# Linear attention half of the first stage: chunks of 64 tokens in 64x64 tiles instead of chunks of 128

### What is the reference?

```python
def step(SK_state, inp):
    q, kk, vk = inp
    ok = jnp.einsum('bhni,bhnj->bhnij', kk, vk)
    SK = jnp.cumsum(ok, axis=2) + SK_state[:, :, None]
    norm = jnp.sqrt(jnp.sum(SK * SK, axis=(-2, -1), keepdims=True)) + 1e-08
    SKn = SK / norm
    y = jnp.einsum('bhni,bhnji->bhnj', q, SKn)
    return (SK[:, :, -1], y)
...
Qn = _chunked(Q, KK, VK)          # scan of step over chunks, state starts at 8 * eye
Qr, Kr = _rotary(Qn), _rotary(K)
scores = jnp.einsum('bhqd,bhkd->bhqk', Qr, Kr) * scale   # then causal mask, softmax, times V, times w_out
```

### What was edited?

The linear half works in chunks of 64 tokens. In each chunk of 128, `half` 0 and 1 are the two halves, on the partitions `rows(half)`:

- L0 and L1 become one step L (L488 of the changed kernel): 16 matmuls of 64 rows x 64 columns, moving 2 x 64 columns. Both heads' scores for all 512 tokens fit a0 and a1. L stands where L0 stood; `lin` has half the size, and DVE multiplies twice instead of four times (L710).
- St has 8 more matmuls (L509): the increment of the first half of each chunk, 64 rows x 64 columns, moving 64. DVE adds them in one more operation of 4 x 64 elements (L724), so that `state` holds one state for each chunk of 64.
- Yi (L520) has 16 matmuls of 64 rows x 64 columns, moving 128, and stands between W0 and W1. It ends with a semaphore `y_intra`, for which Ys waits.
- Ys (L532) has 16 matmuls of the same rows and columns as before, moving 128 instead of 256.
- `yz` has another order (bank = half), so ACT's and DVE's accesses to it are in runs of 64.

```diff
-    SLOT = ("P0 T3 S0 P1 W3 inv P2 S1 L0 outs T0 P3 weights T1 St L1 Xn S2 W0 W1 Yi Ys T2 S3 W2 inc").split()
-    LEAD = "X P0 P1 P2 L0 P3 L1 Xn St Yi Ys inc".split()
+    SLOT = ("P0 T3 S0 P1 W3 inv P2 S1 L outs T0 P3 weights T1 St Xn S2 W0 Yi W1 Ys T2 S3 W2 inc").split()
+    LEAD = "X P0 P1 P2 L P3 Xn St Yi Ys inc".split()
     ACT = "P0 T3 S0 P1 inv P2 S1 T0 P3 T1 S2 Ys T2 S3".split()
-    DVE = "W3 S0 inv S1 L0 outs P3 weights St L1 S2 Ys S3 inc rot scale".split()
+    DVE = "W3 S0 inv S1 L outs P3 weights St S2 Ys S3 inc rot scale".split()
...
-        state = sb("state", [P, TILES, HD])
-        lin = [sb(f"lin{h}", [P, TILES, 2, P]) for h in range(2)]
+        state = sb("state", [P, TILES, 2, HD])
+        lin = [sb(f"lin{h}", [P, TILES, 2, HD]) for h in range(2)]
...
-        yz = ps_a[:].rearrange("p b (c a n) -> p (b c) a n", c=2, a=2)
+        yz = ps_a[:].rearrange("p s (c a n) -> p s c a n", c=TILES, a=2)
+
+        def by_half(tokens):
+
+            return tokens[:].rearrange("p (c s n) -> p s c n", c=TILES, s=2)
...
-                    elif step in ("L0", "L1"):
-
-                        half = int(step[1])
-                        if half == 0:
-                            ready("a0", "P0")
-                            ready("a1", "P0")
+                    elif step == "L":
+
                         for h in range(2):
-                            free(f"a{h}")
-                        for c in (2 * half, 2 * half + 1):
-                            for h in range(2):
-                                t = nc.tensor.matmul(ps[f"a{h}"][:, (c % 2) * 2 * P:(c % 2 + 1) * 2 * P],
-                                                     qv[rows(h), c, 1, :],
-                                                     qv[rows(h), c, :, :].rearrange("p a n -> p (a n)"),
-                                                     start=True, stop=True)
-                                if c % 2:
-                                    t.then_inc(filled[f"a{h}"], 1)
+                            ready(f"a{h}", "P0")
+                        for bank in ("a0", "a1"):
+                            free(bank)
+                        for c in range(TILES):
+                            for half in range(2):
+                                for h in range(2):
+                                    t = nc.tensor.matmul(ps[f"a{h}"][rows(half), c * P:(c + 1) * P]
+                                                         .rearrange("p (a n) -> p a n", a=2),
+                                                         qv[rows(h), c, 1, rows(half)], qv[rows(h), c, :, rows(half)],
+                                                         start=True, stop=True)
+                                    if c == TILES - 1 and half == 1:
+                                        t.then_inc(filled[f"a{h}"], 1)
                     elif step == "St":
...
+                        for c in range(TILES):
+                            at = (TILES - 1 + c) * HD
+                            for h in range(2):
+                                t = nc.tensor.matmul(ps["a2"][rows(h), at:at + HD],
+                                                     tokens[rows(0), c, 2 * P + h * HD:2 * P + (h + 1) * HD],
+                                                     tokens[rows(0), c, h * HD:(h + 1) * HD], start=True, stop=True)
                         t.then_inc(filled["a2"], 1)
                     elif step == "Yi":
 
-                        for half in ("L0", "L1"):
-                            for h in range(2):
-                                ready(f"a{h}", half)
-                        for c in range(TILES):
-                            for h in range(2):
-                                nc.tensor.matmul(yz[rows(h), c, :, :], tokens[:, c, h * HD:(h + 1) * HD],
-                                                 lin[h][:, c, :, :], start=c % 2 == 0, stop=False, skip_group_check=True)
+                        for half in range(2):
+                            ready(f"a{half}", "P3")
+                        for c in range(TILES):
+                            for half in range(2):
+                                for h in range(2):
+                                    t = nc.tensor.matmul(yz[rows(h), half, c, :, :],
+                                                         tokens[rows(half), c, h * HD:(h + 1) * HD],
+                                                         lin[h][rows(half), c, :, :], start=c == 0, stop=False,
+                                                         skip_group_check=True)
+                        t.then_inc(s["y_intra"], 1)
                     elif step == "Ys":
                         ready("a2", "St")
+                        wait(pe, "y_intra", slot, 1)
                         pe.nop(nofuse=True)
-                        for c in range(TILES):
-                            for h in range(2):
-                                t = nc.tensor.matmul(yz[rows(h), c, :, :], state[rows(h), c, :], qv[rows(h), c, :, :],
-                                                     start=False, stop=c % 2 == 1, skip_group_check=True)
-                            if c % 2:
-                                t.then_inc(filled[f"a{c // 2}"], 1)
+                        for half in range(2):
+                            for c in range(TILES):
+                                for h in range(2):
+                                    t = nc.tensor.matmul(yz[rows(h), half, c, :, :], state[rows(h), c, half, :],
+                                                         qv[rows(h), c, :, rows(half)], start=False, stop=c == TILES - 1,
+                                                         skip_group_check=True)
+                            t.then_inc(filled[f"a{half}"], 1)
...
-                    elif step in ("L0", "L1"):
-                        half = int(step[1])
+                    elif step == "L":
                         for h in range(2):
                             full(f"a{h}")
                             nc.vector.tensor_tensor(
-                                lin[h][:, 2 * half:2 * half + 2, :, :].rearrange("p c a n -> p c (a n)"),
-                                ps[f"a{h}"].rearrange("p (c n) -> p c n", c=2),
-                                mem["lin_mask"][:].unsqueeze(1).broadcast_to([P, 2, 2 * P]),
+                                lin[h][:].rearrange("p c a n -> p c (a n)"),
+                                ps[f"a{h}"].rearrange("p (c n) -> p c n", c=TILES),
+                                mem["lin_mask"][:].unsqueeze(1).broadcast_to([P, TILES, P]),
                                 ALU.mult).then_inc(emptied[f"a{h}"], 1)
                     elif step == "St":
                         full("a2")
                         for c in range(TILES - 1):
...
+                        wait(dve, "statec", slot, TILES - 1)
+                        nc.vector.tensor_tensor(state[:, :, 1, :],
+                                                ps["a2"][:, (TILES - 1) * HD:(2 * TILES - 1) * HD]
+                                                .rearrange("p (c n) -> p c n", c=TILES),
+                                                state[:, :, 0, :], ALU.add).then_inc(emptied["a2"], 1)
...
-                        nc.vector.tensor_tensor(zk[:].rearrange("p (c n) -> p c n", c=TILES), yz[:, :, 1, :],
-                                                kkT[:].rearrange("p (c n) -> p c n", c=TILES),
+                        nc.vector.tensor_tensor(by_half(zk), yz[:, :, :, 1, :], by_half(kkT),
                                                 ALU.mult).then_inc(emptied["a1"], 1)
```

More of the change, by code:

```diff
@@ L299, in attention_block @@
         EVENTS = dict(xcopy=2, k_swapped=32, k_cosd=1, k_sind=1, keys=1, y_swapped=32, y_parts=2, query=1, zk=1, zk_sums=1,
-                      statec=2, pows=1, n8=1, scales=1, negs=4, shifts=4, inv=1, wide=1)
+                      statec=3, pows=1, n8=1, y_intra=1, scales=1, negs=4, shifts=4, inv=1, wide=1)
         PHASE = {n: "mix" if n in ("negs", "shifts") else "out" if n in ("inv", "wide") else "in" for n in EVENTS}
@@ L424, in _ @@
                     pe.sem_inc(filled[k], 1)
+                begin(pe, "y_intra")
                 def weights_in(hp, slot):
@@ L498, in body @@
                             for h in range(2):
-                                t = nc.tensor.matmul(ps["a2"][rows(h), c * HD:(c + 1) * HD],
-                                                     tokens[:, c, 2 * P + h * HD:2 * P + (h + 1) * HD],
-                                                     tokens[:, c, h * HD:(h + 1) * HD], start=True, stop=True)
+                                nc.tensor.matmul(ps["a2"][rows(h), c * HD:(c + 1) * HD],
+                                                 tokens[:, c, 2 * P + h * HD:2 * P + (h + 1) * HD],
+                                                 tokens[:, c, h * HD:(h + 1) * HD], start=True, stop=True)
@@ L640, in body @@
                         full("a1")
```

(15 more changed lines are left out.)

2 lines of the change are left out of this document (1 added, 1 removed).

### What did one profiled run look like?

The page is one execution under the profiler, slowest core; times in us unless marked ns, Lnnn a source line. Parts: engine busy times, 40 slices in busy tenths (PEclk is TensorE's granted clock), DMA queues, the critical chain, the costliest instruction groups (busy, mean ns, idle before and its releaser), DMA issues. The chain is left out here.

```text
span 3717.0 us, 106102 instructions
## 1 busy us (share of the span) xinstructions
PE 3420.2 (92%) x43480; PEld 2611.4 (70%) x43480; DVE 2662.9 (72%) x6886; ACT 1684.2 (45%) x3438; POOL 901.7 (24%) x781
## 2 busy tenths in 40 slices
PE   4999999999999999799949999999999999977998
PEld 2777777777777777688836777767677777756887
DVE  3666666666666666688867888888788887857887
ACT  1555555555555555433324444444444444423332
POOL 3323332223323322100002223322332233320000
PEclk9999999999999999899979999999999999988999
DMA  2000000000000000000000000000000000000000
GB/s 89 28 27 28 25 28 28 24 30 26 28 27 28 24 24 24 7 1 0 0 15 17 3 17 3 3 17 3 17 3 3 17 3 3 3 2 1 1 1 23
DMA packets 38391, 60.20 MB, mean 16 GB/s; under 512 B 6960, under 2 KB 16688, under 8 KB 37552
## 3 DMA queue, kind: packets, MB, share of 16 engines
q1 hardware_dynamic: 37936, 53.78, 4.2%
HBM read 18.10 MB, written 2.10 MB: 5 GB/s over the span
## 5 line engine op out<-in xcount | busy, mean ns | idle before, releaser
L663 ACT ACTIVATE a_prob<-a_s,a_shift,a_scale 128x128 f32<-128x128 f32 (+3 forms) x512 | 312.2, 614 | 526.2 <-DVE a_shift L746 526.2
L1548 ACT ACTIVATE ffn_silu<-ffn_ps_g 128x512 f32<-128x512 f32 x272 | 161.3, 599 | 383.7 <-PE ffn_ps_g L1498 371.1
L1491 PEld LDWEIGHTS ffn_ps_y<-moe_down,ffn_hidden 128*128 128x128 f32 x2176 | 282.1, 191 | 41.5 <-issue 20.0
L1491 PE MATMUL ffn_ps_y<-moe_down,ffn_hidden 128*128 128x128 f32 x2176 | 288.1, 275 | 17.4 <-DVE ffn_acc L1652 17.4
L946 POOL TENSOR_TENSOR t_rstd<-t_var_eps,minus_half 128x4 f32<-128x4 f32 x96 | 97.6, 1017 | 792.0 <-DVE t_var_eps L1261 792.0
L1199 ACT COPY t_num<-t_n 128x512 f32<-128x512 f32 x96 | 56.3, 586 | 491.9 <-PE t_n L1007 491.4
L1652 DVE SCALAR_TENSOR_TENSOR ffn_acc<-ffn_ps_y,ffn_combine,ffn_acc 128x128 f32<-128x128 f32 x960 | 269.8, 345 | 7.5
L1664 DVE TENSOR_TENSOR ffn_hidden<-ffn_silu,ffn_ps_u 128x512 f32<-128x512 f32 x272 | 185.5, 684 | 108.7 <-ACT ffn_silu L1548 74.5
L1337 DVE TENSOR_TENSOR t_mixed<-t_s,upto 128x512 f32<-128x512 f32 x384 | 238.4, 684 | 15.7 <-PE t_s L983 13.8
L408 POOL TENSOR_TENSOR a_k_sin<-a_k_swap,sin_swap 128x512 f32<-128x512 f32 x64 | 81.4, 1272 | 669.9 <-DMA a_k_swap<-a_k_own 669.9
L983 PE MATMUL t_s<-t_phi_q,t_kz 32*128 32x64 f32 x6144 | 210.0, 277 | 31.1 <-DVE t_hid L1368 16.5
(11 more groups left out here) (210 smaller groups left out, 8501.1 us busy)
## 6 DMA issues: line engine op xcount, KB each, us to landing
a_k_swap<-a_k_own SPq DMA_DIRECT2D x128, 128.0 KB, 2.1
a_y_swap<-a_y_own SPq DMA_DIRECT2D x128, 128.0 KB, 2.0
a_staged<-in_pairs SPq DMA_DIRECT2D x8, 384.0 KB, 3.1
t_next<-in_t_w SPq DMA_DIRECT2D x12, 256.0 KB, 3.2
t_next_rows<-in_t_rows SPq DMA_DIRECT2D x6, 448.0 KB, 4.1
x<-in_x SPq DMA_DIRECT2D x8, 256.0 KB, 5.1
out<-x SPq DMA_DIRECT2D x1, 2048.0 KB, 8.7
t_next_sq<-in_t_sq SPq DMA_DIRECT2D x6, 256.0 KB, 2.7
```

Source lines behind the costliest of these rows:

```text
L663: nc.scalar.activation(prob[c % 2][h][:, 0:(c + 1) * P], ps[f"s{h}"][:, 0:(c + 1) * P], ACT.Exp, bias=shift[:, k:k + 1], scale=scale[slot. ...
L1491: t = nc.tensor.matmul(ps_y[e % 2][:, c * P:(c + 1) * P], hidden[e % 3][:, c * P:(c + 1) * P], w_down[:, e * P:(e + 1) * P], start=True, s ...
```

### How fast was the old version?

| | us |
|---|---|
| median of 3 runs | 3724.94 (3723.39 to 3729.19) |
| profiled execution, its time | 3718.72 |
| its span | 3717.0 |
| PE busy | 3420.2 (92%) |
| VectorE busy | 2662.9 (72%) |
| ScalarE busy | 1684.2 (45%) |
| GpSimd busy | 901.7 (24%) |
| granted clock of TensorE, mean | 0.976 |

### What did the forecast say?

The prediction took TensorE's gapless row of steps in the first attention stage as the bound. -0.91 us a slot gave -58 us in 64 slots, weight slots -3, together -61: from the median 3724.9 to 3664 us, range 3648 to 3700.

### Faster or slower?

Faster: a run takes 1.5% less time than it did.

| | before | after |
|---|---|---|
| median, us | 3724.16 (3720.04 to 3729.19, 4 runs) | 3669.5 (3664.13 to 3673.02, 4 runs) |
| profiled execution, its time and span | 3718.72, 3717.0 | 3664.13, 3662.3 |
| a typical slot, start of Ys to start of Ys (median) | 22.50 | 21.67 |
| mean over the slots | 22.57 | 21.77 |
| granted clock of TensorE, mean | 0.976 | 0.973 |

The ratio after/before is 0.9852, with a 95% interval of 0.9837 to 0.9868: the change makes the kernel 54.7 us faster. 61 were forecast; 3669.5 lies 5.5 us above 3664 and inside the range.

A forecast was written before the change was run, and what follows sets the result against it.

The forecast's parts named there:

- What bounds: First attention stage: a row of TensorE steps with almost no gap, 1374 of 1400 us busy at full clock.
- swallowed: Rival: a gap at T3 grows by what Ys saved, through slower y_own and zk; around 3725 us, chance 0.03.
- T3's wait: Idle before T3, released by ScalarE's exponential of S3: 0.18 us, said to move as a block with what follows Ys.
- Four tiles in one round: L and Yi: four 64x64 tiles run together, 8 rounds each; rival, only two at a time, about 3777 us, chance 0.09.
- Weight loads uncovered: Rival at L and Yi: weight loads not covered by matmuls, 0.45 us a slot lost, 3693 us, chance 0.10.
- The size of a round: One instruction on every tile in use: 0.108 us for 128 columns, taken as half of 0.215 for 256.
- the sum: All step changes of a slot together: -0.91 us a slot, -58 us in 64 slots.
- Changes of shape: Changing tile shape: +0.09 us at S1's end, +0.10 at S2's entry, 0.15 inside St.
- St: TensorE step given 8 more matmuls: +0.61 us, from eight rounds of 0.058 and one shape change of 0.15.
- y_intra: Ys's new wait for Yi: costs nothing while W1's 0.58 us outlast the 0.2 to 0.3 us tail of Yi's last matmul.
- Yi's wait in the weight slots: Seven slots building the next pair's weights: Yi's 0.38 us wait for VectorE's L1 multiplication goes, -3 us in all.
- T2 or Ys waits: Rival: T2 or Ys waits for VectorE and ScalarE once delays exceed 0.9 us of cover; 3683 us, chance 0.08.

The follow-up runs named there:

- e_two: Changed kernel with the half in the outer loop of L and Yi, so only two of the four tiles take turns: 3722.33 us.
- e_st128: Changed kernel with St's eight new matmuls on all 128 rows instead of 64, so no shape change inside St: 3661.15 us.
- e_order: Changed kernel with Yi behind W1, directly ahead of Ys: 3668.20 us.
- e_pool: Changed kernel with GpSimd's splitting of x (x_hi, x_lo) ahead of its two operations on k: 3668.79 us.
- e_st4: Changed kernel with St on four tiles in two banks; VectorE copies one, adds pairs, then sums in SBUF: 3683.62 us, ratio to before 0.9905.
- e_st4pool: e_st4 with GpSimd's order of e_pool: 3707.61 us, ratio to before 0.9969.
- e_late: e_seq with VectorE's weight operations moved behind S2: 3649.84 us, ratio to before 0.9815.
- e_poollate: e_seq with both GpSimd's order of e_pool and VectorE's weight operations behind S2: 3630.35 us, ratio to before 0.9762.
- e_seq: e_st4's St, but seven VectorE additions of 64 elements with one operand in PSUM, and Yi behind W1: 3655.11 us, ratio to before 0.9812.

### Why was the prediction right, point by point?

- **What bounds.** TensorE's row of steps, at full clock: right. What the steps lost, -0.84 x 64 = -54 us, is what the kernel lost, 54.7. Nothing of it was swallowed; T3's wait stayed with its block (13.4 us in 55 times, 11.7 in 53 before).
- **Four tiles in one round.** Right, and the point on which all hung. The four starts within 20 ns every 109.5 ns show it, and e_two shows its worth: without it the gain is nil. The forecast for that rival, 1.91 a step and 3777, was too dark, since TensorE starts free tiles' matmuls ahead of time: two tiles at a time cost 0.49 a step here, not 0.86. That holds for the order tried in e_two; a shape in which two tiles never run beside the other two wasn't tried.
- **Weight loads uncovered.** Refuted: a round is 0.1095, not 0.136.
- **The size of a round.** This is the term that was off. 0.108 was taken as half of 0.215; measured are 0.1095 for 128 columns on any number of tiles. L, Yi, W0, W1 and Ys have 8, 8, 2, 4 and 16 such rounds, 38 a slot: 38 x 0.0015 = 0.06 us, 4 us in 64 slots, most of the 0.07 by which the sum missed. It shows most plainly at Ys, 1.895 after 1.875: the same columns in halves aren't quite free.
- **Changes of shape.** Right in size: 0.098 at S1's end and 0.104 at S2's entry (forecast 0.09 and 0.10), and 0.145 inside St by e_st128 (forecast 0.15). The Trainium skill (TensorEngine Tiling, Key Properties) says that a change of mode drains TensorE; the records don't show a drain, but the extra time at each change fits one, and this is its price.
- **St.** +0.61, as forecast: eight rounds and one change.
- **y_intra.** No cost, because W1 covers it; without W1, 0.20 us (e_order). Right, tail included.
- **Yi's wait in the weight slots.** Gone, as forecast. But the 3 us were given back: `inc` waits 3.7 us more.
- **What was missed.** Of GpSimd's x_lo the prediction asked only whether it still ends before P0. It does, but it was moved 0.9 us closer to VectorE's scan too, with which it collides in the odd slot. The step that failed is that check: it followed who waits for the result, not who works beside the operation. e_pool shows the cause, by taking x_lo away: 8.4 us fall to 4.2, and e_two, by moving it back from the scan: 3.9.
- **T2 or Ys waits.** Neither does after, but for 0.5 us at Ys once. From the last exponential's end to T2's start there are 0.84 us at the median, where 0.9 were forecast; that is luck. The slot of the earlier trace rows isn't typical: its multiplication at L746 takes 0.16 us, but before, it is longer in 51 of 64 slots, 1.21 at the median, beside GpSimd's `keys`. So the cover before was 0.34 us and not 1.4, and it grew where the forecast let it shrink, because after, the multiplication starts near the end of k_sin in 62 slots, ahead of `keys`, and takes 0.30 at the median. With 1.21 nothing of the 0.9 would have been left. A typical slot before (timeline, all engines):

```profile
1063.72 1.27 POOL L412 TENSOR_TENSOR a_keys<-a_k_cos,a_k_sin 128x512 f32<-128x512 f32 x1 [0.17 <-POOL a_k_sin L408]
1063.80 1.21 DVE L746 TENSOR_TENSOR a_shift<-a_neg_max,a_scale 128x2 f32<-128x2 f32 x1
```

  In nine slots after, the last exponential even ends after T2's start, by up to 0.24 us; T2 needs it for its last three transposes alone. e_pool and e_st4 do bring the rival about, by holding operations of VectorE for about a microsecond.

### What carries over to other kernels?

Count matmuls in rounds over the tiles they use, and write the loop so that neighbouring matmuls use different tiles; the same instructions in another order gave back the whole gain here. When a step moves, look at each operation on GpSimd and ask which two-operand SBUF operation of VectorE now runs beside it, even when its own reader has time to spare. An accumulation whose operand can stay in PSUM is safe beside GpSimd, and one step's gain on TensorE may need an order on two other engines before it arrives.

### What did the runs show of the hardware?

- **VectorE and GpSimd.** Operations of VectorE with both operands in SBUF are held when they begin while GpSimd's k_sin, `keys` or x_lo runs: additions of 64 elements take up to 1.29 us instead of 0.22 (e_st4pool), of 256 elements 1.55 instead of 0.42, w_lo 1.77 instead of 0.83, the scan up to 2.34 instead of 1.22 (e_late). Additions with one operand in PSUM are not: 224 or 225 ns in all 320 that begin beside x_lo (e_poollate). The Trainium skill (SBUF — State Buffer, SBUF: two separate sides) calls the shared port pair an exclusive lock that whoever starts first keeps for the whole instruction. The trace agrees: the addition at 1100.79 ends with the GpSimd operation that began before it; in e_st4pool 34 additions into which k_sin begins take 0.22 to 0.23 us; and x_lo, begun behind the scan, takes 1.99 to 2.16 instead of 1.27 (e_seq).
- **Matmuls out of turn.** TensorE started matmuls of free tiles ahead of six pending ones of busy tiles (e_two), which makes 12.5 rounds of 16.
- **Prices on TensorE.** A round of f32 matmuls takes 0.1095 us for 128 columns, on two tiles or on four; a change of shape 0.10 between steps, 0.145 inside one; a matmul that waits for the semaphore of the one ahead of it 0.20.
